# K of the first two chunks by column blocks of Wk, chunk remainders in the middle, and three row blocks on other cores

### Which function is being tuned?

```python
xn = _layernorm(x, axis=-1)                    # x: (2, 8192, 2048)
x = x + attn(xn) + ffn(xn)
...
# attn: 16 heads of 128, causal
q = (x @ Wq + bq).reshape(b, h, t, dh)         # a plain reshape: rows of q mix tokens
k = (x @ Wk + bk).reshape(b, t, h, dh).transpose(0, 2, 3, 1)
v = (x @ Wv + bv).reshape(b, t, h, dh).transpose(0, 2, 1, 3)
weights = softmax(q @ k * scale + causal_mask)
out = (weights @ v) @ Wo + bo
...
# ffn: scores x @ Wr.T over 32 experts, top 2, rank-16 experts U and V, a gate
```

### Which lines change?

Blocks 0, 46 and 56 change places: 0 to place 0, 46 to place 3, 56 to place 2. Own blocks are then 31, 15, 10, 8, and blocks with K and V 31, 46, 57, 64. A last chunk of one to three blocks moves to the middle of the run, and a remainder of one is taken as 3 + 2. K of chunks 0 and 1 is computed block of four columns by block (four groups of chunk 0, the transposes of chunk 1, four of chunk 1, four of chunk 0, and so on). Wk and Wq are stored on the host by groups of 128 columns; the first four groups of Wk are loaded singly, and rows 4 to 7 follow them. The start normalises eight blocks, with all sixteen transposes of chunk 1 copied out by ScalarE. Own rows of chunks 0 and 1 are stored behind K. The place is two numbers, compared in nested pairs. The last block's output is stored in four parts. An early Ln on ScalarE loads its table.

```diff
-OWN = [list(range(1, 31)), list(range(31, 46)), [0, *range(46, 56)], list(range(56, 64))]
+OWN = [list(range(31)), list(range(31, 46)), list(range(47, 57)), [46, *range(57, 64)]]
+PAIRS = [[0, 3], [1, 2]]
...
-        self.sub = [min(4, b - 4 * c) for c in range(self.nkv)] + \
-                   [min(4, self.n - 4 * q) for q in range(self.nq)]
+        def split(n):
+            return [4] * (n // 4 - (n % 4 == 1)), [[], [3, 2], [2], [3]][n % 4]
+        (kv, kvr), (q, qr) = split(b), split(self.n)
+        self.sub = kv[:6] + kvr + kv[6:] + q + qr
...
-        units = [("K", 0, *sets(1)), ("K", 1, 0, 0), ("V", 0, 0, 0), ("V", 1, *sets(2))]
+        units = [("V", 0, 0, 0), ("V", 1, *sets(2))]
...
+        for x in range(32):
+            self.groups.append(("K", x // 4 % 2, x // 8 * 4 + x % 4,
+                                range(16, 32) if x == 3 else range(0)))
...
+            for b in range(NVC):
+                for c in range(2):
+                    k_store(c, b)
...
+            own_store(0)
...
+                nw = NVC if i == P.n - 1 else 1
+                w = D // nw
+                for x in range(nw):
+                    E.wait_ge(s_e2, 2 * (NVC * i + NVC // nw * (x + 1)))
+                    E.dma_start(out=out[i * 128:(i + 1) * 128, x * w:(x + 1) * w],
+                                in_=xout(i)[:, x * w:(x + 1) * w]).then_inc(s_out[i % NXR], 16)
...
         def gpsimd_start(E):
             for t in range(4):
                 E.dma_start(out=xrow(t), in_=xb[t * 128:(t + 1) * 128, :]).then_inc(s_x[t], 16)
-            w_load(E, R0, 0, wk, s_w[0])
-            E.wait_ge(s_x[3], 16)
-            w_load(E, R0, 1, wk, s_w[1])
+            for i in range(4):
+                g_load(E, i, 1, wk, s_wk[i])
+            for t in range(4, 8):
+                E.wait_ge(s_tr, 4 * (t - 3))
+                E.dma_start(out=xrow(t), in_=xb[t * 128:(t + 1) * 128, :]).then_inc(s_x[t - 4], 16)
+            E.wait_ge(s_wk[1], 16)
+            g_load(E, 4, 4, wk, s_w[1])
...
-            for t in range(4):
+            for t in range(8):
                 for q in range(4):
                     ln_stats(E, t, q)
...
+                if n == 2:
+                    ln_rstd(E, 4)
                 if n == 3:
+                    for t in range(4, 8):
+                        if t < 7:
+                            ln_rstd(E, t + 1)
+                        tr_copies(E, t)
...
-            return E.to_reg(E.value_load(pls[0:1, 0:1]))
+            pair = E.to_reg(E.value_load(pls[0:1, 0:1]))
+            side = E.to_reg(E.value_load(pls[0:1, 1:2]))
+            for x in range(2):
+                with E.If_eq(pair, x):
+                    for y in range(2):
+                        with E.If_eq(side, y):
+                            program(E, PLANS[PAIRS[x][y]])
```

More of the change, by code:

```diff
@@ L87, in __init__ @@
             self.grp0[kind, c] = len(self.groups)
-            late = 4 if (kind, c) == ("K", 0) else 0
             for i in range(ng):
-                lo, hi = (min(m, max(0, x - late) * m // (ng - 2 - late)) for x in (i, i + 1))
+                lo, hi = (min(m, x * m // (ng - 2)) for x in (i, i + 1))
                 self.groups.append((kind, c, i, range(first + lo, first + hi)))
@@ L169, in __init__ @@
         for i, k in enumerate(blk):
-            part = self.own[k // 4]
-            if part and i % 4 and part[-1][1] + part[-1][3] == k % 4:
+            c = self.chunk[k]
+            part, l = self.own[c], k - self.t0[c]
+            if part and i % 4 and part[-1][1] + part[-1][3] == l:
                 G, lb, slot, m = part[-1]
@@ L174, in __init__, with kgrp, kblk @@
             else:
-                part.append((i // 4, k % 4, i % 4, 1))
+                part.append((i // 4, l, i % 4, 1))
+    def kgrp(self, c, i):
+        return i // 4 * 8 + c * 4 + i % 4 if c < 2 else self.grp0["K", c] + i
+    def kblk(self, c, cb):
+        return cb * 2 + c if c < 2 else c * 4 + cb
     def nown(self, c):
@@ L204, in build_nc @@
     xq = nc.dram_tensor("xq", [NOMAX * 128, D], F32, kind="ExternalInput").ap()
-    wq = nc.dram_tensor("wq", [D, D], F32, kind="ExternalInput").ap()
-    wk = nc.dram_tensor("wk", [D, D], F32, kind="ExternalInput").ap()
+    wq = nc.dram_tensor("wq_g", [DC, 128, D], F32, kind="ExternalInput").ap()
+    wk = nc.dram_tensor("wk_g", [DC, 128, D], F32, kind="ExternalInput").ap()
     wv = nc.dram_tensor("wv", [D, D], F32, kind="ExternalInput").ap()
@@ L220, in build_nc @@
     of_i = nc.dram_tensor("ones_f", [1, 128], F32, kind="ExternalInput").ap()
-    pl_i = nc.dram_tensor("place", [1, 1], I32, kind="ExternalInput").ap()
+    pl_i = nc.dram_tensor("place", [1, 2], I32, kind="ExternalInput").ap()
     em_i = nc.dram_tensor("e_mat", [S, 128 * JC], BF16, kind="ExternalInput").ap()
@@ L259, in build_nc @@
         bks = e(nc.sbuf_tensor("bks", [128, DC], F32))
-        pls = e(nc.sbuf_tensor("pls", [1, 1], I32))
+        pls = e(nc.sbuf_tensor("pls", [1, 2], I32))
         onf = e(nc.sbuf_tensor("onf", [1, 128], F32))
@@ L294, in wblk, with wgrp @@
             return mem[:, r + cb * DC * 512: r + (cb + 1) * DC * 512]
+        def wgrp(i):
+            return mem[:, R0 + i * D: R0 + (i + 1) * D]
         def xnt(b):
@@ L395, in build_nc @@
         LAG = 3
-        LATE = {4: lambda P: 0, 8: lambda P: P.grp0["V", 0] + 8}
         NRT = 18
@@ L407, in build_nc @@
             sem(n) for n in ("ident", "consts", "masks", "wrs", "bo", "u", "vf"))
+        s_wk = [sem(f"wk{i}") for i in range(4)]
         s_w = [sem(f"w{i}") for i in range(NVC)]
@@ L428, in build_nc @@
         s_tx = [sem(f"xt_dma{i}") for i in range(2)]
+        s_tbl = sem("table")
         s_mm, s_aev, s_dev, s_ones = sem("mm"), sem("act_ev"), sem("dve_ev"), sem("v_ones")
@@ L464, in sync_start @@
                 E.dma_start(out=o, in_=i).then_inc(s_cst, 16)
-            for cb in range(NVC):
-                E.dma_start(out=bvb(cb), in_=bv_i[:, cb * 512:(cb + 1) * 512]).then_inc(s_bv, 16)
             E.dma_start(out=mks[:], in_=mk_i).then_inc(s_mk, 16)
@@ L478, in own_store, with k_store @@
                     ).then_inc(s_ost[c % 2], 16)
-            def k_store(c):
+            def k_store(c, b):
                 w = P.sub[c] * 128
[L482 to L489, removed]
+                kb = P.kblk(c, b)
+                E.wait_ge(s_aev, P.na[P.kgrp(c, 4 * b + 3) + 1])
+                E.dma_start(
+                    out=kt_scr.rearrange("(k p) r -> p k r", p=128
+                                         )[:, 4 * b: 4 * b + 4, P.t0[c] * 128: P.t0[c] * 128 + w],
+                    in_=kst(kb % 2).rearrange("p (k r) -> p k r", r=CH)[:, :, 0:w],
+                ).then_inc(s_kst[kb % 2], 16)
             def v_store(c):
@@ L496, in v_store @@
                     E.dma_start(
-                        out=v_scr[4 * b: 4 * b + 4, :, c * 516: c * 516 + w
+                        out=v_scr[4 * b: 4 * b + 4, :, P.t0[c] * 129: P.t0[c] * 129 + w
                                   ].rearrange("h p n -> p h n"),
@@ L531, in xo_load @@
                             ).then_inc(s_xol[b], 16)
+            for b in range(NVC):
+                for c in range(2):
+                    k_store(c, b)
+                if b == 1:
+                    for cb in range(NVC):
+                        E.dma_start(out=bvb(cb), in_=bv_i[:, cb * 512:(cb + 1) * 512]
+                                    ).then_inc(s_bv, 16)
+            own_store(0)
             for kind, c in P.units:
@@ L535, in sync_program @@
                     own_store(c)
-                    k_store(c)
+                    for b in range(NVC):
+                        k_store(c, b)
                 elif kind == "V":
                     v_store(c)
+                    if c == 0:
+                        own_store(1)
                 else:
@@ L635, in sync_program @@
                     ac_load(G + 1)
-                E.wait_ge(s_e2, 2 * NVC * (i + 1))
-                E.dma_start(out=out[i * 128:(i + 1) * 128, :], in_=xout(i)
-                            ).then_inc(s_out[i % NXR], 16)
+                nw = NVC if i == P.n - 1 else 1
[4 more added lines that the diff above has]
+                                in_=xout(i)[:, x * w:(x + 1) * w]).then_inc(s_out[i % NXR], 16)
                 if i >= 1 and i - 1 + NXR < P.n:
@@ L642, in sync_program @@
             for i in range(NXR):
-                E.wait_ge(s_out[i], 16 * len(range(i, P.n, NXR)))
+                last = (NVC - 1) * (i == (P.n - 1) % NXR)
+                E.wait_ge(s_out[i], 16 * (len(range(i, P.n, NXR)) + last))
         def w_load(E, r, cb, src, s):
@@ L649, in w_load, with g_load @@
             ).then_inc(s, 16)
+        def g_load(E, i, m, src, s):
+            E.dma_start(out=mem[:, R0 + i * D: R0 + (i + m) * D].rearrange("p (g n) -> p g n", n=D),
+                        in_=src[i: i + m].rearrange("g p n -> p g n")).then_inc(s, 16)
         def gpsimd_start(E):
@@ L666, in x_load @@
```

(90 more changed lines are left out.)

### What does the profiler show before the change?

How to read it: one execution, slowest core, us unless ns; L and a number is a source line. 1 busy time by engine, 2 the same in 40 slices (tenths; PEclk the granted TensorE clock), 3 DMA queues, 4 the chain that set the end, 5 groups by cost and what they waited for, 6 DMA issues and landing times.

```text
span 3001.6 us, 51446 instructions; the slowest of 8 cores (2932.7 to 3001.6 us)
## 1 busy us (share of the span) xinstructions
PE 2945.1 (98%) x21412; PEld 1725.5 (57%) x21412; DVE 539.1 (18%) x1024; ACT 1109.7 (37%) x1116; POOL 59.9 (2%) x95
## 2 busy tenths in 40 slices
PE   4999999999999999999999999999999999999999
PEld 2444444444444444444444444478888888888844
DVE  2113213212212212212213023000000000000023
ACT  2200110010010011011011101179999999999900
POOL 1100000000000000000000000000000000000000
PEclk9999999999999999999999999999999999999999
DMA  9946433433433343433235843963213223222232
GB/s 160 165 82 113 78 74 74 84 73 69 84 78 73 75 84 71 72 83 78 71 78 130 172 78 78 258 161 129 72 71 132 71 79 124 71 93 108 76 135 112
DMA packets 297330, 297.98 MB, mean 99 GB/s; under 512 B 175827, under 2 KB 277236, under 8 KB 289780
## 3 DMA queue, kind: packets, MB, share of 16 engines
q1 hardware_dynamic: 115908, 185.22, 18.8%
q0 software_dynamic: 48048, 75.63, 17.0%
q10 hardware_dynamic: 133120, 33.56, 6.2%
HBM read 242.86 MB, written 89.39 MB: 111 GB/s over the span
## 4 chain that ended last, share of the span: by engine, by line
PE 70%; ACT 25%; issue 4%; DMA 1%; ACTq 0%; DVE 0%; POOL 0%; SPq 0%; DVEq 0%; POOLq 0%
PE ps L764 33%; PE ps L756 29%; ACT mem L1218 24%; PE ps L879 4%; PE ps L827 1%; PE ps L850 1%; PE ps L875 1%; DMA mem<-xo_scr 1%; PE ps L809 0%; DMA mem<-xb 0%; ACTq L1217 0%; PE ps L714 0%; ACT mem L1121 0%; PE ps L735 0%; DVE bns L891 0%
## 5 line engine op out<-in xcount | busy, mean ns | idle before, releaser
L764 PE MATMUL ps<-mem 128*128 128x512 bf16 x4608 | 1004.2, 381 | 8.2 <-ACT mem L1160 7.0
L756 PE MATMUL ps<-mem 128*128 128x512 bf16 x4096 | 886.7, 380 | 0.0
L1218 ACT ACTIVATE mem<-ps 128x1536 bf16<-128x1536 f32 (+1 forms) x656 | 870.4, 1488 | 15.4 <-PE ps L827 14.5
L764 PEld LDWEIGHTS ps<-mem 128*128 128x128 bf16 x4608 | 451.2, 98 | 553.5 <-issue 15.4
L756 PEld LDWEIGHTS ps<-mem 128*128 128x128 bf16 x4096 | 400.4, 98 | 483.0
L850 PE MATMUL ps<-mem 128*128 128x129 bf16 x7744 | 552.1, 221 | 0.4 <-ACT mem L1218 0.4
L827 PE MATMUL ps<-mem 128*128 128x256 bf16 (+2 forms) x3920 | 529.5, 271 | 8.6 <-ACT mem L1218 7.2
L850 PEld LDWEIGHTS ps<-mem 128*128 128x128 bf16 x7744 | 497.4, 98 | 15.4 <-issue 0.7
L1160 ACT ACTIVATE mem<-ps,bks 128x512 bf16<-128x512 f32 x256 | 175.6, 687 | 805.9 <-PE ps L764 802.5
L827 PEld LDWEIGHTS ps<-mem 128*128 128x128 bf16 x3920 | 308.1, 97 | 83.9 <-issue 14.3
L955 DVE TENSOR_TENSOR mem<-ps,mem 128x512 bf16<-128x512 f32 x256 | 177.3, 693 | 829.0 <-PE ps L756 829.0
(11 more groups left out here) (63 smaller groups left out, 254.1 us busy)
## 6 DMA issues: line engine op xcount, KB each, us to landing
v_scr<-mem SPq DMA_DIRECT2D x64, 516.0 KB, 5.1
mem<-v_scr SPq DMA_DIRECT2D x16, 2064.0 KB, 13.2
mem<-xb POOLq DMA_DIRECT2D x64, 512.0 KB, 6.1
kt_scr<-mem SPq DMA_DIRECT2D x64, 512.0 KB, 4.8
mem<-kt_scr SPq DMA_DIRECT2D x16, 2048.0 KB, 8.2
mem<-wk POOLq DMA_DIRECT2D x4, 2048.0 KB, 30.7
mem<-wv POOLq DMA_DIRECT2D x4, 2048.0 KB, 34.4
mem<-wq POOLq DMA_DIRECT2D x4, 2048.0 KB, 16.6
```

Source lines behind the costliest of these rows:

```text
L756: mm = E.matmul(pf[n % 4], xnt(b)[:, dc * CH + rs * 128: dc * CH + (rs + 1) * 128], wblk(R1, vc)[:, dc * 512:(dc + 1) * 512], start=(dc == ...
L764: mm = E.matmul(pf[n % 4][:, 0: sub * 128], wblk(R0, i // 4)[:, dc * 512 + (i % 4) * 128: dc * 512 + (i % 4 + 1) * 128], xnt(b)[:, dc * CH ...
L1218: E.activation(out=ptp(n)[:, 0:w], in_=scp(n)[:, 0:w], func=AF.Exp, bias=-C_SHIFT, scale=SCALE).then_inc(s_ex, 1)
```

### What were the times without the change?

| | before |
|---|---|
| times of three runs, us | 3003.86, 3067.32, 3586.18 |
| median, us | 3067.32 |
| profiled execution, us (longest span on core 3) | 3003.2 (3001.6) |
| spans of cores 0 to 3, us | 2932.7, 2943.9, 2939.2, 3001.6 |
| spans of cores 4 to 7, us | 2935.2, 2945.0, 2939.0, 3000.7 |
| TensorE busy on core 3, us | 2945.1 (98% of the span) |
| ScalarE, VectorE busy on core 3, us | 1109.7, 539.1 |
| own blocks of places 0 to 3 | 30, 15, 11, 8 |
| blocks with K and V of places 0 to 3 | 31, 46, 56, 64 |

### Did it help?

Faster: a run takes 0.78% less time than it did.

| | before | after |
|---|---|---|
| six runs, us | 3003.86 to 3586.18 | 2975.06 to 3111.56 |
| median of the six, us | 3036.15 | 2982.23 |
| runs compared, us | 3003.86, 3004.20, 3004.98 | 2975.06, 2976.09, 2978.56, 2985.90, 2987.52 |
| profiled execution, us (longest span, on core 3) | 3003.2 (3001.6) | 2978.56 (2976.6) |
| spans of cores 0 to 3, us | 2932.7, 2943.9, 2939.2, 3001.6 | 2973.6, 2922.4, 2948.4, 2976.6 |

The ratio is 0.9922, with a 95% interval of 0.9899 to 0.9945: the kernel is 0.8% faster, some 23 us. The runs from 3067 us up before, and the one of 3112 us after, are left out, because in them the cores of a die showed a lower clock.

A forecast was written before the change was run, and what follows sets the result against it. The prediction took TensorE on the last-ending core, core 3, to bound the run. It summed 3001.6 - 16 (attention) - 12 (start) - 2 (end) = 2972 us for core 3 and predicted 2970 us, range 2945 to 2992.

The forecast's parts named there:

- Attention of core 3, forecast 16 us less: Core 3's attention: 160 fewer block pairs save 11 us in products with V and 5 us in score matmuls.
- The products with V: Core 3's attention: 160 pairs fewer at 0.071 us each, so 11 us go.
- The score matmuls: Core 3's attention: their number stays about the same, ten only become narrower; 5 us less, an estimate.
- The start, forecast 12 us less: Core 3 before its first K eviction: nested pairs and K of two chunks gain 12 of 36 us of TensorE waits.
- The mechanism that was named: Core 3's start: nested pairs shorten the chain of four place comparisons; each Wk block is needed half as early.
- The end, forecast 2 us less: Core 3 after VectorE's last sum: 4.5 us remain for one store; storing in quarters gives 2 us.
- Core 0 stays behind core 3: Core 0 with a 31st own block: 2932.7 becomes 2969 us, less some 10 at the start, behind core 3.
- The slower outcome that was named: Start loses 20 us to competing loads and stalled transposes, core 0's block takes 50 us, ending at 3010 us; slower by over 2% 0.04.

### Why was the prediction right in direction and wrong in its parts?

The main cause of the measured 0.8% is the exchange of blocks: core 3, which ended last, has 160 pairs of a query and a key block fewer in attention, and its attention stage fell from 882.9 to 863.8 us. With the own blocks put back in the changed kernel it was 882.9 again, core 3 ended at 2996.8 in place of 2976.6, and the ratio to the kernel before was 0.9988; with the new blocks alone in the kernel before, core 3 ended at 2984.7 in place of 3001.6, and the kernel took 2987 to 2988 us against 3001 to 3004.

*The time.* 2970 us was forecast, from 2945 to 2992; the runs took 2975 to 2988. The forecast gain was 33 us and the measured one some 23. Core 3 was to gain 30 us and gained 25.0: 3.1 more than forecast in attention, 4.9 less at the start, 3.6 less at the end and 0.4 more elsewhere. The 2970 also lies 2 us below the forecast's own sum for the span of core 3, with no term for it, while a time is some 2 us longer than the longest span. And in the two runs in which core 4 ended last, the time was 2985.9 and 2987.5 us, against 2975.1 to 2978.6 in the other three.

*Attention of core 3, forecast 16 us less.* Measured 19.1. The products with V went as reckoned (11 us forecast, 12.3 less busy time). The score matmuls were undersized: counted as 5 us because their number hardly changes, they lost 11.2 by their row, with 32 fewer and more of the narrow ones (326 ns with 384 columns, 219 with 128). The two rows overlap; TensorE as a whole was busy 18.2 us less in this stage. ScalarE, which the forecast left out, is as full there (870.4 of 882.9 us before) and lost 17.8 us, with 16 tiles of exponentials fewer. That both shrank by as much was luck for a forecast that counted only one; no run shrank one alone.

*The start, forecast 12 us less.* On core 3 it gave 9.1 us at the first K matmul and 7.1 at the first score matmul. The mechanism that was named holds, a long way to the program of place 3 and a late Wk, but it was sized as a sum, and it is a chain. With the place compared in turn and the rest of the change kept, TensorE waited 29.3 us again and the first V matmul came at 177.4 us; with the nested pairs alone in the kernel before it waited 16.3 us for Wk and V came at 172.4; before the change it came at 168.3, with both at 160.1. The Trainium skill, in "Runtime: NRT & Kernel Launch", section "Instruction fetch mechanics", says that a taken branch to code outside the loaded window forces a fetch by DMA before execution goes on. The trace agrees as far as it goes: on core 3 one of the two instruction queues moved 23 packets in the first 65 us before and 9 after, 19 with the place compared in turn and the rest of the change kept, and 9 with nested pairs alone. The Trainium skill, in "Advanced Engine Details and Errata", section "Control Flow Timing", puts a compare-and-branch at about 108 ns; by that, as an estimate, the comparisons saved would be under half a microsecond. The measured step of TensorE's first transpose, from 29.0 to 16.5 us, is far above that, so by that price the comparisons do not account for it. The runs show the delay and the packets; that the delay is the fetch is argued, not shown.

*The end, forecast 2 us less.* The store in four parts gives that: 4.5 us behind VectorE's last sum became 2.6 where the place was compared in turn. The nested pair, forecast as a gain of the start only, costs 3.5 us there, so the change ends 1.6 us later.

*Core 0 stays behind core 3: this step failed.* Core 0 was to end at 2959 us (one block more for 36 us, 10 less at the start), 13 before core 3. In the five compared runs cores 0 and 4, which have the same place, ended at 2953.4 to 2985.5 us, 2967.6 on the mean, and in two of them core 4 ended last, at 2983.9 and 2985.5, and set the time. Two sizes in the step were wrong in opposite directions, and that the mean came within 9 us of the forecast is luck. The start gave these cores not 10 but 26 us: with the old blocks in the changed kernel they ended at 2909.5 us on the mean of nine runs, against 2935.8 in the kernel before. The 31st block cost not 36 but 58 us, from 2909.5 to 2967.6. Its work was reckoned well: with the 31 blocks cut into other groups the two cores ended at 2943.2 on the mean of four runs, 34 us above the 2909.5 of 30 blocks. The other 24 us come with the cut of 31 blocks into groups, which the forecast, by counting matmuls, did not look at. With it only 12 pairs lie between the second group of a head and the fourth, which uses the same accumulators, and TensorE waits for VectorE's normalisation of the second: 24.0 us in 16 waits on core 0, against 8.1 in 6 with the other cut, which puts a whole tile between them. In 12 of the 15 waits of over half a microsecond the normalisation was itself held by a DMA, by the kernel's order the transposition that is queued behind 3 MB of loads. The attention stage of core 0 took 951.2, 944.5 and 940.2 us in three kernels with this cut, and 926.6 with the other. With the other cut all four runs lay between 2973.3 and 2976.3 us.

*The slower outcome that was named,* the start 20 us longer and the block 50 us dear, came true for the block only (58 us on the mean); the start went the other way.

What stays open: why core 4 reached 2985 us in two runs, 12 us above its own profiled run; there is no trace of them. Its mean granted clock was 0.991 there, against 0.994. In the profiled run the granted clock of core 0 is below 1 in four of sixteen equal stretches of attention (0.94 or 0.97); behind the longest of TensorE's waits there, 6.5 us, it was 0.50, the level of 1.2 GHz, from 1556 to 1559 us. Whether such stretches make up the 12 us is not shown.

### What carries over to other kernels?

When the slowest core gives work away, the time moves until the next core is last, so reckon the receiver with the same care, and not by its matmuls alone: one block more can change how its work is cut, as here, where the cut of 31 blocks left too little work between two groups that share accumulators, and the normalisation between them waited for a small transfer queued behind large ones. A start with two limits one behind the other gives nothing for either alone; undo each half by itself before calling the other useless. And read a gain on the core that ends last: without the exchange of blocks, the new start gave 22 us to core 0 and 23 to core 1 in the profiled executions, and 5 to core 3, the one that set the time.

### What did the runs show of the hardware?

The way to a core's program was a cost of its own. With the place compared in turn, TensorE on core 3 stood still for 29.0, 29.3 and 29.3 us in three kernels before its first transpose, and ScalarE for 21.6, 18.9 and 19.1 us behind its shared start, with no wait that the profile shows; with nested pairs TensorE began at 16.5 to 18.1 us, as soon as rows were there, and ScalarE stood so for 6.9 us in one of four kernels and not in the others. The end was longer with nested pairs: by 3.5 us behind the last work of core 3, together with three or four packets in the instruction queue that the kernels without them do not show.

A small transfer issued behind large ones landed late here: on core 0 of the changed kernel the store that waits for a transposing DMA followed it by 9.0 to 18.7 us in the 15 places where three loads of 1 MB were issued just ahead of it on the same queue, and by 2.4 us elsewhere (median of 160).
